# Residual rows carried to second-choice order by scatter, in place of a reconstruction from normed rows

### What does this kernel compute?

```python
x = x + layernorm(rwkv(layernorm(x)))        # time mixing, k/v/r products, WKV recurrence, Wo
x1 = x                                       # the residual rows that the change is about
h2 = layernorm(x1)
logits = h2 @ router_w                       # E = 8 experts, K = 2
topw, topi = top_k(softmax(logits), 2)
h = silu(einsum('nd,edf->nef', h2, w1)); ye = einsum('nef,efd->ned', h, w2)
routed = einsum('ne,ned->nd', combine, ye)   # combine holds topw at topi
gu = h2 @ shared_gate_up
shared = sigmoid(h2 @ shared_gate_w) * ((silu(gate) * up) @ shared_down)
out = x1 + layernorm(routed + shared)
```

### What was edited?

Every chunk's x1 rows are scattered by GpSimd to the second-choice place in a new DRAM tensor d_x1: four indirect DMAs for each chunk, between the scale of the next input and the scatter of the shared result. x1 gets two buffers for this, and its load waits for the scatter of the chunk two before instead of for h2_normed of the chunk before. In the second pass SyncE loads d_x1 by blocks (256 KB each) into the four buffers xk, two steps behind load_result, and back() is gone from DVE; final() waits for the load. d_x1's block ends get zero rows, as the other tensors have them (nine more writes of 256 KB). The two extra numbers of each row and their GpSimd instructions (two small ones and a copy into h2n for each chunk) go; the columns stay and hold zeros. To make room, the two squares share one scratch tile sqo, lowf and ioti lie in hf, with waits for that.

The diff, cut to its core:

```diff
@@ -381,6 +386,8 @@
                 for s in range(2):
                     sp.dma_start(d_xd[s][E * CAP:E * CAP + BLK, :].rearrange("(p j) d -> p j d", p=P), zt
                                  ).then_inc(s_tail, 16)
+                sp.dma_start(d_x1[E * CAP:E * CAP + BLK, :].rearrange("(p j) d -> p j d", p=P), zt[:, :, 0:D]
+                             ).then_inc(s_tail, 16)
                 sp.dma_start(d_xs[E * CAP:E * CAP + BLK, :].rearrange("(p j) d -> p j d", p=P), zt[:, :, 0:D]
                              ).then_inc(s_tail3, 16)
                 sp.dma_start(d_ys[E * CAP:E * CAP + BLK, :].rearrange("(p j) d -> p j d", p=P), zt[:, :, 0:D]
@@ -400,10 +407,11 @@
             def tail_2(e):
             def tail_2(e):
                 r = sp.value_load(tail[0:1, 1, e:e + 1], min_val=0, max_val=E * CAP - BLK)
                 sp.dma_start(d_xd[1][bass.ds(r, BLK), :].rearrange("(p j) d -> p j d", p=P), zt).then_inc(s_tail2, 16)
+                sp.dma_start(d_x1[bass.ds(r, BLK), :].rearrange("(p j) d -> p j d", p=P), zt[:, :, 0:D]).then_inc(s_tail2, 16)
                 sp.dma_start(d_ys[bass.ds(r, BLK), :].rearrange("(p j) d -> p j d", p=P), zt[:, :, 0:D]).then_inc(s_tail4, 16)
 
 ...
                 if 0 < i - 3 < NCH:
-                    sp.wait_ge(s_h2, n(i - 3 - 1, NT, NT))
-                    sp.dma_start(x1[:, :, :], x_v[i - 3]).then_inc(s_xr, 16)
+                    if i - 3 >= 2:
+                        sp.wait_ge(s_scx, 16 * NT * (i - 4))
+                    sp.dma_start(x1_of(i - 3), x_v[i - 3]).then_inc(s_xr, 16)
             ends = tails()
 ...
                 sp.dma_start(xb[b % NX], d_xd[s][bass.ds(r, BLK), :].rearrange("(p j) d -> p j d", p=P)
                              ).then_inc(s_xb[b % NX], 16)
 
@@ -441,28 +450,38 @@
                 if w >= NYB:
                     sp.wait_ge(*landed(w - NYB))
                 rows_in = d_xs if w < NB1 else d_ys
-                sp.dma_start(yb[w % NYB], rows_in[bass.ds(first_row[w % (LY + 1)], BLK), :].rearrange("(p j) d -> p j d", p=P)
+                sp.dma_start(yb[w % NYB], rows_in[bass.ds(first_row[w % (LX + 1)], BLK), :].rearrange("(p j) d -> p j d", p=P)
                              ).then_inc(s_yl[w % NYB], 16)
 
-            for b in range(NB + LY):
+            def load_residual(v):
+                w = NB1 + v
+                if v >= 4:
+                    sp.wait_ge(s_fin, 2 * (v - 3))
+                sp.dma_start(xk[v % 4], d_x1[bass.ds(first_row[w % (LX + 1)], BLK), :].rearrange("(p j) d -> p j d", p=P)
+                             ).then_inc(s_x1l[v % 4], 16)
+
+            for b in range(NB + LX):
                 if b == NB1:
                     sp.wait_ge(s_tab, 5)
-                    sp.wait_ge(s_tail2, 16 * E)
+                    sp.wait_ge(s_tail2, 16 * 2 * E)
                 if b < NB:
                     load_block(b)
                 if b == 1:
                     shared_tails(ends)
                 if 3 <= b < 3 + E:
                     tail_2(b - 3)
-                if b >= LY:
+                if LY <= b < NB + LY:
                     if b == LY:
                         sp.wait_ge(s_scy, 16 * NT * NCH)
                         sp.wait_ge(s_tail3, 16 * (E + 1))
                     if b - LY == NB1:
                         sp.wait_ge(s_tail4, 16 * (E + 1))
+                        sp.wait_ge(s_scx, 16 * NT * NCH)
                         for w in range(NB1 - NYB, NB1):
                             sp.wait_ge(*landed(w))
                     load_result(b - LY)
+                if b - LX >= NB1:
+                    load_residual(b - LX - NB1)
 
             for w in range(NB - NYB, NB):
 ...
@@ -513,7 +532,6 @@
 
                     pool.wait_ge(s_sqh, n(c - 4, NT, NT))
                     pool.wait_ge(s_nb[2], c - 3)
-                    pool.wait_ge(s_ex, n(c - 4, 2, 2))
                 norm_scale(0, c, mv[:, 0, :, :], nmx[:, c % 4, :])
 
             def scale_o(m):
@@ -533,23 +551,30 @@
                 g.tensor_tensor(rstd[:, 2, :], var[:, 2, :], mhalf[:, :], ALU.pow).then_inc(s_rs[2], 1)
                 pool.wait_ge(s_rs[2], m + 1)
                 g.tensor_tensor(nb[:, 2, :], nmx[:, m % 4, :], rstd[:, 2, :], ALU.mult).then_inc(s_nb[2], 1)
-                if m >= 2:
-                    pool.wait_ge(s_exc, m - 1)
-                g.tensor_tensor(ext[:, m % 2, :, 0], var[:, 2, :], rstd[:, 2, :], ALU.mult).then_inc(s_ex, 1)
-                g.tensor_copy(ext[:, m % 2, :, 1], nmx[:, m % 4, :]).then_inc(s_ex, 1)
 
             def scatter(m, s):
                 if s == 0:
                     pool.wait_ge(s_h2, n(m, NT, NT))
-                    pool.wait_ge(s_ex, n(m, 2, 2))
-                    g.tensor_copy(h2n_of(m)[:, :, C_EXT:XW], ext[:, m % 2, :, :]).then_inc(s_exc, 1)
-                    pool.wait_ge(s_exc, m + 1)
+                    if m == NCH - 1:
+                        pool.wait_ge(s_num, NCH)
+                        pool.wait_ge(s_den, NCH)
+                        g.memset(h2x[:, :, C_EXT:XW], 0.0).then_inc(s_hx, 1)
+                        pool.wait_ge(s_hx, 1)
                 pool.wait_ge(s_pl, n(m, NPL, L_DST))
                 pool.wait_ge(s_wt, n(m, NWT, W_CW))
                 for j in range(NT):
                     k = s * NT + j
                     g.indirect_dma_start(d_xd[s], bass.IndirectOffsetOnAxis(ap=ixs[:, m % 2, k:k + 1], axis=0),
                                          h2n_of(m)[:, j, :], None).then_inc(s_sct, 16)
+
+            def residual_scatter(m):
+                pool.wait_ge(s_x1, n(m, NT, NT))
+                pool.wait_ge(s_sqh, n(m, NT, NT))
+                pool.wait_ge(s_h2, n(m, NT, NT))
+                pool.wait_ge(s_pl, n(m, NPL, L_IX))
+                for j in range(NT):
+                    g.indirect_dma_start(d_x1, bass.IndirectOffsetOnAxis(ap=ixs[:, m % 2, NT + j:NT + j + 1], axis=0),
+                                         x1_of(m)[:, j, :], None).then_inc(s_scx, 16)
 
             def shared_scatter(m):
                 pool.wait_ge(s_pl, n(m, NPL, L_IX))
@@ -578,6 +603,8 @@
                     scale_h2(i - 4)
                 if 0 < i < NCH:
                     scale_in(i)
+                if on(i - 5):
+                    residual_scatter(i - 5)
                 if on(i - 6):
                     shared_scatter(i - 6)
 
@@ -722,7 +749,7 @@
 ...
             def o_tile(j):
@@ -733,22 +760,24 @@
 
                 if m:
                     act.wait_ge(s_va[1], m)
+                    act.wait_ge(s_sqh, n(m - 1, NT, NT))
                 for j in range(NT):
                     act.wait_ge(s_O, n(m, 2, j // 2 + 1))
-                    if n(m, NT, j) >= 2:
+                    if j >= 2:
                         act.wait_ge(s_sqo, n(m, NT, j) - 1)
-                    A.activation(sqo[:, 0, j % 2, :], o_tile(j), ACT.Square, accum_out=sq[:, 0, j:j + 1]).then_inc(s_sqo, 1)
+                    A.activation(sqo[:, j % 2, :], o_tile(j), ACT.Square, accum_out=sq[:, 0, j:j + 1]).then_inc(s_sqo, 1)
 
             def squares_h2(m):
 
                 act.wait_ge(s_x1, n(m, NT, NT))
                 act.wait_ge(s_nb[0], m + 1)
+                act.wait_ge(s_sqo, n(m, NT, NT))
                 if m:
                     act.wait_ge(s_va[2], m)
                 for j in range(NT):
-                    if n(m, NT, j) >= 2:
+                    if j >= 2:
                         act.wait_ge(s_sqh, n(m, NT, j) - 1)
-                    A.activation(sqo[:, 1, j % 2, :], x1[:, j, :], ACT.Square, bias=nmx[:, m % 4, j:j + 1],
+                    A.activation(sqo[:, j % 2, :], x1_of(m)[:, j, :], ACT.Square, bias=nmx[:, m % 4, j:j + 1],
                                  accum_out=sq[:, 1, j:j + 1]).then_inc(s_sqh, 1)
 
 ...
@@ -1016,8 +1046,8 @@
                 dve.wait_ge(s_xr, 16 * (m + 1))
                 dve.wait_ge(s_rs[1], m + 1)
                 for j in range(NT):
-                    V.scalar_tensor_tensor(out=x1[:, j, :], in0=o_tile(j), scalar=rstd[:, 1, j:j + 1],
-                                           in1=x1[:, j, :], op0=ALU.mult, op1=ALU.add).then_inc(s_x1, 1)
+                    V.scalar_tensor_tensor(out=x1_of(m)[:, j, :], in0=o_tile(j), scalar=rstd[:, 1, j:j + 1],
+                                           in1=x1_of(m)[:, j, :], op0=ALU.mult, op1=ALU.add).then_inc(s_x1, 1)
 
             def sums(i):
 ...
@@ -1128,6 +1158,7 @@
 
                     dve.wait_ge(s_sct, 16 * 2 * NT * (m - 1))
                     dve.wait_ge(s_scy, 16 * NT * (m - 1))
+                    dve.wait_ge(s_scx, 16 * NT * (m - 1))
 ...
                     V.scalar_tensor_tensor(out=t, in0=outB[w % 3][:, j * D:(j + 1) * D], scalar=xb[w % NX][:, j, col:col + 1],
                                            in1=t, op0=ALU.mult, op1=ALU.add).then_inc(s_y, 1)
 
-            def back(v):
-
-                w = NB1 + v
-                if v >= 4:
-                    dve.wait_ge(s_fin, 2 * (v - 3))
-                for j in range(2):
```

(63 more changed lines are left out.)

### What did one profiled run look like?

One profiled execution on the slowest core, in us unless ns is written; L12 is line 12 of the kernel. 1 busy time (PEld: TensorE's weight loads), 2 busy tenths in 40 slices (PEclk: granted clock), 3 DMA queues, 4 the chain that ended last, 5 costly groups with the idle time before them and its releaser, 6 DMA issues.

```text
span 1674.8 us, 35120 instructions
## 1 busy us (share of the span) xinstructions
PE 1526.2 (91%) x9960; PEld 1367.9 (82%) x9960; DVE 1406.1 (84%) x3210; ACT 1314.5 (78%) x2699; POOL 1100.9 (66%) x1167
## 2 busy tenths in 40 slices
PE   4899999999999999999999996668999988888882
PEld 3678888888888888888888885568999988878882
DVE  4799998998998898899899888547777769989994
ACT  3788988898898898888898888545777767777772
POOL 1156677677677677677767767635666647777776
PEclk9999999999999999999999998779999999999997
DMA  4113223222222222322322212278787755665661
GB/s 120 39 52 97 94 82 102 99 86 93 91 86 84 87 86 82 93 82 75 103 76 82 90 63 69 101 261 301 244 246 241 240 172 159 194 199 182 204 200 69
DMA packets 122316, 214.42 MB, mean 128 GB/s; under 512 B 19975, under 2 KB 62730, under 8 KB 122128
## 3 DMA queue, kind: packets, MB, share of 16 engines
q1 hardware_dynamic: 90064, 126.13, 25.3%
q0 software_dynamic: 32064, 86.04, 14.1%
HBM read 116.37 MB, written 99.39 MB: 129 GB/s over the span
## 4 chain that ended last, share of the span: by engine, by line
PE 63%; POOL 10%; issue 8%; DVE 5%; DMA 4%; SPq 2%; ACT 2%; DVEq 0%; POOLq 0%; ACTq 0%
PE PS L1401 47%; PE PS L1581 4%; POOL d_ys L591 4%; PE PS L1597 3%; POOL out L609 3%; PE PS L1393 3%; PE PS L1464 2%; POOL d_xd L551 2%; PE PS L1462 2%; PE PS L1562 1%; SPq L434 1%; POOL rsw L603 1%; DMA out<-vv,wqh 1%; SPq L436 0%; ACT h2n L725 0%
## 5 line engine op out<-in xcount | busy, mean ns | idle before, releaser
L551 POOL DMA_INDIRECT d_xd<-h2n,ixs x248 | 308.7, 1245 | 192.3 <-DVE h2n L1153 124.4
L1401 PE MATMUL PS<-hTh,wqh 128*128 128x512 f32 x768 | 305.5, 398 | 17.1 <-ACT kk L646 11.9
L1401 PE MATMUL PS<-hTl,wqh 128*128 128x512 f32 x768 | 305.0, 397 | 0.0
L1401 PE MATMUL PS<-hTh,wql 128*128 128x512 f32 x768 | 304.8, 397 | 0.0
L1401 PEld LDWEIGHTS PS<-hTh,wqh 128*128 128x128 f32 x768 | 145.7, 190 | 52.0 <-ACT kk L646 13.2
L1401 PEld LDWEIGHTS PS<-hTh,wql 128*128 128x128 f32 x768 | 145.5, 189 | 34.2
L1401 PEld LDWEIGHTS PS<-hTl,wqh 128*128 128x128 f32 x768 | 145.7, 190 | 33.1
L558 POOL DMA_INDIRECT d_xs<-ysh,ixs x124 | 132.0, 1065 | 43.5 <-issue 43.5
L1581 PE MATMUL PS<-rkh 128*128 128x256 f32 x284 | 87.8, 309 | 22.4 <-DVE rkl L1373 21.0
L1597 PE MATMUL PS<-weh,h2h 128*128 x380 | 107.9, 284 | 0.0
L1597 PE MATMUL PS<-weh,h2l 128*128 x380 | 107.8, 284 | 0.0
(11 more groups left out here) (308 smaller groups left out, 5742.8 us busy)
## 6 DMA issues: line engine op xcount, KB each, us to landing
xin<-in_L_attn_x SPq DMA_DIRECT2D x32, 512.0 KB, 4.2
x<-in_L_attn_x SPq DMA_DIRECT2D x32, 512.0 KB
wqh<-d_xd SPq DMA_DIRECT2D x60, 272.0 KB, 3.3
wql<-d_xd SPq DMA_DIRECT2D x60, 272.0 KB, 3.9
d_xd<-ee SPq DMA_DIRECT2D x18, 272.0 KB, 3.3
wel<-in_L_ffn_w SPq DMA_DIRECT2D x16, 256.0 KB
d_xd<-h2n,ixs POOLq DMA_INDIRECT x248
kk<-d_xs SPq DMA_DIRECT2D x12, 256.0 KB
```

Of the source, the lines that this page charges most:

```text
L551: g.indirect_dma_start(d_xd[s], bass.IndirectOffsetOnAxis(ap=ixs[:, m % 2, k:k + 1], axis=0), h2n_of(m)[:, j, :], None).then_inc(s_sct, 16)
L1401: ins = mm_(out_ap, l, r, start=(k == 0), stop=(k == len(todo) - 1))
```

### How fast was the old version?

| | before |
|---|---|
| time, median of 3 runs | 1677.66 us (1676.37 to 1680.29) |
| profiled execution: own time, span | 1676.52 us, 1674.8 us |
| mean granted TensorE clock | 0.969 |
| PE busy | 1526.2 us (91%) |
| DVE busy | 1406.1 us (84%) |
| ACT busy | 1314.5 us (78%) |
| POOL busy | 1100.9 us (66%) |
| HBM read, written | 116.37 MB, 99.39 MB |

### What did the forecast say?

The prediction took GpSimd, becoming full, to bound the first stage and a loop of DMA landings through VectorE and GpSimd the last pass. It summed 1677.7 - 8 + 9 + 3 to about 1682 us, range 1655 to 1704.

### What happened to the run time?

Change in run time: +8.2%.

| | before | after |
|---|---|---|
| time, median | 1676.55 us (8 runs, 1674.25 to 1680.29) | 1815.2 us (8 runs, 1805.61 to 1823.24) |
| profiled execution: own time, span | 1676.52 us, 1674.8 us | 1811.62 us, 1809.9 us |
| mean granted TensorE clock | 0.969 | 0.947 |
| first stage, from the first to the last write of the index tile ixs | 976.6 us, 31.50 a chunk | 1112.0 us, 35.87 a chunk |
| from the first block of the first-choice pass to the first output scatter | 278.9 us | 286.5 us |

The ratio is 1.082, 95% interval 1.0796 to 1.0847: slower by 8.2%. The first stage grows by 135.4 us, and the span as a whole by 135.1 us. The two passes behind it change by +7.6 and -4.1 us, and the stretch between the last write of ixs and the first block of the first-choice pass by -3.7 us.

What follows compares the result with a forecast made beforehand.

Steps and rivals of the forecast that it cites:

- First stage: Chunk loop before the two passes: four scatters add 5.5 us of GpSimd time a chunk, copy returns 1.0; +9 us.
- GpSimd becomes full: In the chunk loop, net 4.5 us meets 3.8 us of GpSimd waiting; estimated loss 0.3 us in each of 31 chunks.
- The later x1 load works in the same direction: In the chunk loop, loading x1 later was also expected to slow it; no size of its own was given.
- The bytes of the residual rows: In the last pass each block loads 256 KB more, beside some 800 KB, so transfers should lengthen; no separate size.
- First-choice pass: Pass before the last: some 2 MB of extra zero rows at a DMA share of 0.78 and 250 GB/s; +3 us.
- Second-choice pass: Last pass: VectorE loses back(), but a DMA loop stays; about 0.11 us gained a block, -8 us in all.
- a loop of landings: Last pass: landed output rows, SyncE's d_ys load, VectorE, GpSimd's scatters and their DMA; only back()'s 0.6 to 0.8 us leave.
- the gain of 20 us: Last pass: the best case over 71 blocks, if its pitch fell to a floor of 3.78 us a block.

### Why was the prediction wrong?

The forecast was 1682 us with a range of 1655 to 1704; the change takes 1815.2 us. That it would be slower had been given 0.48 and came true, but not by the path forecast. The main cause is a wait that the forecast did not have: in the first stage VectorE may write a chunk's row indices (the tile ixs, two slots) only when the shared rows of the chunk two before have landed in DRAM, and the change makes them land later. VectorE stands idle for 158 us there in all, where the kernel before waited nothing. With a third slot for the indices and nothing else changed the kernel took 1736.9 us (ratio to the kernel before 1.037, 1.0349 to 1.0384), which takes 85 of the first stage's extra 135 us away.

Step by step:

- **First stage, +9 us forecast, +135.4 us measured. This is the step that failed.** The forecast set GpSimd's extra work of 4.5 us a chunk against its idle time of 3.8 us and let the rest cost the stage 0.3 us a chunk. The cost of the four scatters was nearly right: 5.5 us a chunk forecast, 1.07 us and 0.37 us each measured. What failed is that they were set against GpSimd's idle time alone. But GpSimd stands in a loop: index write, d_xd scatters, scales, the new residual scatters, shared scatter, landing, and then the next index write. That loop had its own spare, and it was small: in the kernel before, the indices were written 4.9 us after the last shared scatter's end, and the rows landed 3.2 us after it (means, 200 to 1000 us), which leaves 1.6 us. Pushing the shared scatter back by some 5 us uses that up. In the trace the wait did not show at all, since a wait that is met in time leaves no idle time; it stood in the code, and only the landing times told how near it was.

- **The parts of the 135 us**, from kernels that add the change's actions one at a time to the kernel before (one run each, so good to a few us; the kernel before ran at 1676.1 us beside the second row's kernel and at 1672.0 us beside the third's and the fourth's). The last column is VectorE's idle time ahead of the index write:

| added to the kernel before | first stage | step | idle before the index write |
|---|---|---|---|
| nothing | 976.6 us | | 0 |
| GpSimd's work: four empty indirect DMAs behind the shared scatter | 1008.8 us | +32.2 | 1.8 us |
| the scatters ahead of the shared one, with real rows of a constant | 1036.2 us | +27.4 | 92.6 us |
| x1's load waits for those scatters | 1094.0 us | +57.8 | 146.4 us |
| the change itself | 1112.0 us | +18.0 | 158.3 us |

  The second and third steps, those that bring the index wait, are 85.2 us together, and the third slot alone took 85.1 us away: the same size from two sides, within the few us that single runs are good for. The wait is longer than its cost (92.6 us of idle time with a step of 27.4 us), because part of it replaces waits that VectorE had elsewhere. With the empty DMAs behind the shared scatter VectorE waited 24.7 us for GpSimd's rstd from 500 to 811 us, and no such wait shows there once they stand ahead of it.

- **"GpSimd becomes full", 9 us forecast.** Nearly true, and worth 32 us in the first stage instead: with four empty indirect DMAs behind the shared scatter, which is GpSimd's work in the change without its bytes, the kernel took 1712.0 us, beside 1676.1 us before. TensorE, which had been busy for 310.7 of 311 us in this stage (500 to 811 us), fell to 301.9. The forecast took 0.7 us a chunk as the excess and halved it; the pitch rose by 1.04 us. GpSimd still waited 1.3 us a chunk for VectorE's statistics of the next input (0.6 us before), so not all of its idle time could be filled. That this wait is the difference was not tested.

- **"The later x1 load works in the same direction."** Named, but given no size, and it is the largest single part of the table, 57.8 us. It does not act through x1: VectorE waits for no load of x1 in the kernel that adds it, nor in the change. The load of 512 KB now waits for the residual rows to land, xin's load stands behind it in SyncE's order, and both go out at the moment at which the shared rows must land. With this wait alone added, the index write came 4.20 us after the last shared scatter instead of 1.96. In the kernel before, with xin's load alone issued beside that scatter, the rows landed after 3.2 us. The Trainium skill says that each DMA engine goes round the queues that have work, a packet at a time ("DMA: Bandwidth & Descriptors", "Queues, rings and completion order"). That a scatter from GpSimd's queue lands later beside 1 MB from SyncE's agrees with it, by these 2.2 us; no run shows the packets taking turns. The Trainium skill, "DMA: Bandwidth & Descriptors", section "Anatomy of one DMA — SWDGE (gpsimd) path", puts the fixed cost of such a DMA at about 2.0 us, mostly the receipt of the last write. The 1.78 us between the end of the last shared scatter and the release, with no big load issued beside it, are near that, though counted from the end of GpSimd's instruction. The Trainium skill, "Perfetto Trace Analysis" ("DMA Instruction — SWDGE (GPSIMD)"), says that such an instruction's end in a profile is the end of its descriptors, not of the data. The traces here agree: 1.8 to 4.2 us lie between.

- **The bytes of the residual rows.** They were taken as a load only for the later passes, and rightly: with real rows in place of empty DMAs, ahead of the shared scatter, the first stage took 1036.2 us against 1046.1, so they cost nothing in it that one run of each can show.

- **First-choice pass, +3 us forecast.** From its first block to the first output scatter it took 286.5 us, 278.9 before: +7.6. The direction is right. How 3 us come of some 2 MB was not worked out; at the 250 GB/s of that stretch 2 MB are 8 us, near the 7.6, but no run separates the zero rows from other things.

- **Second-choice pass, -8 us forecast: the sign was right, the size half.** From the first output scatter to the end 284.0 us, 288.1 before: -4.1. The reading that the pass goes by a loop of landings and not by VectorE alone held. VectorE's busy share fell from 0.945 to 0.81 and the pitch of a block only from 4.06 to 4.00 us, at a DMA share of 0.76 in place of 0.63. VectorE's waits for d_ys loads rose from 12.1 us (1390 to 1620 us of the kernel before) to 40.8 us (1540 to 1770 us of the changed one): the load of the last pass turned from VectorE's time into DMA latency. The output rows took longer to land, 3.9 us in the median against 3.1. That it was the loop was read from the chain and the waits; no run took the extra load away alone. One reading behind this term was wrong: the first-choice pass was put at 3.78 us a block as a floor, from 1926 TensorE instructions in 1080 to 1340 us. Its first block starts only at 1107.8 us, and from 1150 to 1340 us the 1602 instructions, 28 a block, make 3.32 us. So the gain of 20 us that the forecast took as the most was no bound; nothing near it was measured.

- **What stays open.** 18 us between the last kernel of the table and the change. They differ in x1's second buffer, in the source of the rows and the waits for it, and in the shared scratch tile of the squares; none of these was run alone. The index wait is part of them, as its idle time rose by 12 us. The mean granted clock of TensorE was 0.96 from 500 to 900 us after and 1.00 before, with TensorE busy 365 of 400 us instead of 400. It came with TensorE's new idle time, and with the third index slot it was 1.00 again (500 to 811 us); what part of the loss it holds was not measured.

The place of the residual scatter is no way out: behind the shared scatter the kernel took 1843.2 us, and then VectorE waits 6.4 us a chunk for x1's load instead.

### What carries over to other kernels?

Before you add work to an engine, list every semaphore that its later instructions release, with the time between the release and the need, also those waits that show no idle time. For a DMA count from the landing and not from the end of the instruction that issues it. The smallest of these spares counts, and not the idle time of the engine alone. Where a program holds a buffer until the rows of a scatter have landed, as this one holds its indices, the number of slots has to cover the issue, the landing and what else runs in the DMA engines then. A duration that you take from one place of a trace may hold only there: look at what ran beside it. A new wait on a queue that issues in order moves every transfer behind it as well: see what they will meet.

### What did the runs show of the hardware?

- An indirect DMA of 128 rows held GpSimd for 1.06 us on average although all its rows were out of bounds, and for 1.05 us with 128 rows of 1 KB in the same place: here GpSimd's time did not come from the bytes.
- The time from the end of an indirect DMA on GpSimd to the release of what waits for its rows was 1.78 us (four empty DMAs in front of it), 1.96 us (512 KB of rows in front of it) and 4.20 us (1 MB of direct loads issued just before). Where one load of 512 KB was issued beside it, as in the kernel before, the rows landed after 3.2 us.
- A GpSimd copy of 128x48 took 0.21 us, and 1.06 us where it started inside a VectorE instruction that reads two SBUF tiles (128x1024, 1.22 us); it then ended just behind that instruction.
